# A routed mixture-of-experts kernel: six token groups instead of eight ahead of the first expert tile, a second tile table at eight counted groups, and two tiles beside each later group and beside the last routing

## The chip, the cores and the metric

The kernel runs on one core of one Trainium2 chip. The metric is the device time of one execution in microseconds (us). Engines go by the names of the profile: PE is TensorE, DVE is VectorE, ACT is ScalarE, POOL is GpSimd, SP is SyncE, which here only issues DMAs. "q" behind a name is an engine's queue.

## What is computed

```python
x = x + _L0_gnn_ref(_layernorm(x), adj, gnn_weight, gnn_bias)     # x: 64 x 128 x 256, adj: 128 x 128
x = x + _L0_ffn_ref(_layernorm(x), Wg, bg, W1, W3, W2)            # 8 experts, 256 -> 512 -> 256

def _L0_ffn_ref(...):
    logits = xt @ Wg + bg
    top_vals, top_idx = top_k(logits, 2)
    top_probs = softmax(top_vals)
    # each token: the sum over its two experts of prob * ((silu(xt @ w1) * (xt @ w3)) @ w2)
```

There are 8192 tokens. Each expert product is made of three float16 products (high by high, high by low, low by high).

## The kernel before

**Phase 1** goes over 16 groups of 512 tokens. For a group n, PE multiplies by the adjacency (`z`, L1223) and by the weight (`gnn`, L1238 and L1240), ACT moves the result of `z` out (`take_z`, L631), DVE adds the input (`residual`, L845) and takes the statistics, ACT normalises (L649) and makes the high halves of the rows (`high_parts`, L660), POOL makes the low halves (`low_parts`, L488), PE turns the rows and multiplies by the router (`finish`, L1253 and L1271), DVE picks two experts (`route`) and works out the places (`places`), and POOL writes each row twice to a table in DRAM, sorted by expert (`scatter`, eight indirect DMAs, L499). `finish`, `route` and `scatter` of a group come in the step of the next group, or the one after.

**Phase 2** goes over 71 tiles of 256 rows, all of one expert each. SP loads a tile transposed (`load_tile`, `xt`, L395, and the small `xr`, L400); PE makes four pairs of up products (L1356); ACT takes the silu (L610); DVE multiplies (`hid`, L1077) and makes low halves (L1063); PE makes the down products of the tile before (`down`, L1328); DVE scales them (`scale_y`, L1100), and POOL adds them to the output by two indirect DMAs (`add`, L534). DVE's `take_target` (L1057) of tile i waits until the add of tile i-2 has landed, and POOL's add of a tile waits until the add before it has landed.

**The two phases overlap.** A tile can be loaded once it is full. At a count of 6 groups at least 17 tiles are sure to be full (6 x 4 - 7), and `early_table` on DVE works out which (their rows, weights and experts: `tile_row`, `tile_weights`, `tiles_ready`). Steps 0 to 7 handle one group each (`lead_step`), steps 8 to 14 a group and two tiles, step 15 ("last") only group 15, and step 16 ("end") only its routing. The remaining tiles follow (`tiles_after`): tiles 14 to 16, then from tile 17 a loop of two, whose table (`late_table` and `located`) DVE makes beside tiles 14 to 16. Before tile 17 is loaded, SP stores blank rows behind each expert's last row (`pad_rows`, eight DMAs, L435).

**The lead steps also prepare the weights.** Steps 1 to 4 square them for a norm; from step 4 on they are cut into float16 halves, one pair of experts a step (q = 0 to 3). A pair has six pieces of 128 x 1024. ACT makes the high half of each (`cut_weights`, L686), DVE the low half of five (`low_weights`, L971), POOL that of the sixth in two instructions (L510, L515). The halves of a piece overwrite the weights of the expert before, so ACT's piece waits until the low half of that expert's same piece is made (`w_low`, `w_low_pool`):

```python
LOW_MADE = {0: DVE_PIECES - 1, 1: DVE_PIECES, 3: DVE_PIECES + 1, 4: DVE_PIECES + 2, 5: DVE_PIECES + 3}
...
if piece != 2:
    act.wait_ge(w_low, (n - FIRST_CUT) * DVE_PIECES + LOW_MADE[piece])
elif not is_first(n, FIRST_CUT + 1):
    act.wait_ge(w_low_pool, n - FIRST_CUT)
```

Every engine works through its instructions in the order in which they are written, with semaphores between the engines; there is no scheduler. PE's first tile waits for all weights.

Of the kernel before, what the change touches and what calls it, by code (L numbers as in the profile page):

```python
# [14 lines left out]
P = 128  # L15
# [26 lines left out]
def build(nc, x, adj, gnn_w, gnn_b, wg, bg, w1, w3, w2, out):  # L42
# [33 lines left out]
    FIRST_CUT = SQUARES  # L76
    assert HC * D == PIECE and PAIR * SQUARES == E and PAIR * CUTS == E and FIRST_CUT + CUTS == LEAD + 1
    INTERLEAVED = PER_STEP * (NG - 2 - LEAD)
    assert (NG - LEAD) % 2 == 1 and INTERLEAVED < EARLY and (NT - EARLY) % 2 == 0
# [5 lines left out]

    DVE_LINKS = {"cut": 36, "tiles": 36}
# [10 lines left out]
    with ExitStack() as ctx:  # L97
# [80 lines left out]
        full = sb("full", [P, E], F32)  # L178
# [121 lines left out]
        def phase1_steps(engine, step, between, steps=None):  # L300

            def pairs(n0, n1, kind):

                base = steps.at + steps.done if steps is not None else 0
                with engine.Fori(0, (n1 - n0) // 2) as i:  # L310
                    for k in range(2):
                        if steps is not None:
                            steps.restart(i * (2 * DVE_LINKS[kind]) + (base + k * DVE_LINKS[kind]))
                        step(i * 2 + (n0 + k), (n0 + k) % 2, kind)
                        assert steps is None or steps.done == DVE_LINKS[kind], (kind, steps.done)
                if steps is not None:
                    steps.restart(base + (n1 - n0) * DVE_LINKS[kind])
# [4 lines left out]
            pairs(FIRST_CUT + 1, LEAD, "cut")  # L322
            step(LEAD, LEAD % 2, "cut")
            between()
            step(LEAD + 1, (LEAD + 1) % 2, "tiles")
            step(LEAD + 2, (LEAD + 2) % 2, "tiles")
            pairs(LEAD + 3, NG - 2, "tiles")
            step(NG - 2, (NG - 2) % 2, "tiles")
            step(NG - 1, (NG - 1) % 2, "last")
            step(NG, NG % 2, "end")  # L330
# [5 lines left out]
        def tiles_after(engine, tile, after={}):  # L336


            for i in range(INTERLEAVED, EARLY):
# [3 lines left out]
            with engine.Fori(0, (NT - EARLY) // 2 - 1) as i:  # L343
                for k in range(2):
                    tile(i * 2 + (EARLY + k), (EARLY + k) % 2)
# [44 lines left out]

# [1074 lines left out]
```

## Time and profile before

| | |
|---|---|
| median of 3 runs | 863.07 us (862.66 to 867.12) |
| the profiled execution | 864.95 us, span of its instructions 863.2 us |
| PE busy | 750.2 us (87% of the span) |
| DVE, ACT, POOL busy | 561.3, 420.1, 421.1 us |
| mean granted clock of PE | 0.932 |

The span runs from the first to the last instruction; the execution is 1.75 us longer. PE is the engine with the most work; where it is idle, another engine or a DMA is late.

### The profile page before, as it was taken

The page shows a single profiled execution, that of the slowest core. Times are in us where ns is not written, and L with a number is a line of the kernel's source. Part 1 is how long each engine was busy: PE and PEld are TensorE (multiplying, and loading weights), DVE is VectorE, ACT ScalarE, POOL GpSimd, SP SyncE. Part 2 cuts the span into 40 slices and gives each one's busy share as a digit, 9 for nine tenths or more (in the row PEclk, how much of TensorE's full clock was granted, in tenths as well). Part 3 has the DMA queues.
Part 4 walks back from the last instruction along what each step waited for, and adds up shares of the span by engine and source line. Part 5 has one row for each costly group of instructions (what it writes and reads, how often), then busy time and mean ns, then how long its engine had stood idle before and what let it go on. Part 6 is the DMA issues. An engine that isn't in the chain of part 4 may idle for free. (4 is left out here: it accounts for less than half of the span.)

```text
span 863.2 us, 23445 instructions
## 1 busy us (share of the span) xinstructions
PE 750.2 (87%) x6460; PEld 636.5 (74%) x6461; DVE 561.3 (65%) x2041; ACT 420.1 (49%) x1010; POOL 421.1 (49%) x365
## 2 busy tenths in 40 slices
PE   4688456689999999859699999999999999999992
PEld 3455344467777878748588888888888888888881
DVE  5667798876778777745565655665565556655651
ACT  3657676446566676632334434443444344434431
POOL 2247677537655666666334334433443344334433
PEclk9889676689999999969799999999999999999997
DMA  6983333346355564526454445445544444455433
GB/s 235 331 289 116 99 100 99 99 117 159 91 115 118 128 146 106 93 71 196 66 72 68 55 74 74 67 57 73 74 64 59 74 74 61 62 74 74 61 50 37
DMA packets 149662, 88.08 MB, mean 102 GB/s; under 512 B 100209, under 2 KB 141298, under 8 KB 149618
## 3 DMA queue, kind: packets, MB, share of 16 engines
q1 hardware_dynamic: 122866, 51.08, 25.0%
q0 software_dynamic: 26752, 36.46, 23.3%
q8 instruction: 22, 0.36, 0.2%
q14 instruction: 22, 0.18, 0.1%
HBM read 21.89 MB, written 47.00 MB: 80 GB/s over the span
## 5 line engine op out<-in xcount | busy, mean ns | idle before, releaser
L1356 PE MATMUL bank<-xt,weights 128*128 128x256 f16 x3408 | 391.5, 275 | 8.7 <-DMA xt<-routed 8.2
L1356 PEld LDWEIGHTS bank<-xt,weights 128*128 x3408 | 335.4, 99 | 51.7 <-issue 9.3
L534 POOL DMA_INDIRECT out_dram<-y,target x142 | 222.6, 1568 | 302.8 <-DVE y L1100 260.3
L610 ACT ACTIVATE silu<-bank,silu_scale 128x256 f32<-128x256 f32 x284 | 134.1, 472 | 220.3 <-PE bank L1356 203.2
L1328 PE MATMUL bank<-weights,shared 128*128 x1704 | 197.8, 273 | 0.8 <-DVE shared L1063 0.3
L1328 PEld LDWEIGHTS bank<-weights,shared 128*128 128x128 f16 x1704 | 165.8, 98 | 22.6 <-issue 3.1
L600 ACT CAST shared<-shared 128x256 f16<-128x256 f32 x284 | 113.5, 400 | 93.8 <-DVE shared L1077 93.8
L499 POOL DMA_INDIRECT routed<-rows,slot_index x128 | 130.6, 1020 | 58.2 <-issue 58.2
L1077 DVE SCALAR_TENSOR_TENSOR shared<-bank,up_scale,silu 128x256 f32<-128x256 f32 x284 | 131.7, 481 | 37.4 <-ACT silu L610 34.6
L1063 DVE TENSOR_TENSOR shared<-shared 128x256 f16<-128x256 f32 x284 | 121.6, 428 | 15.5 <-ACT shared L600 1.9
L1057 DVE CAST target<-staged 128x2 uint32<-128x2 int32 x71 | 12.1, 170 | 146.0 <-DMA out_dram<-y,target 146.0
L1240 PE MATMUL bank<-gw_sb,zt 128*128 128x256 f32 x256 | 85.3, 463 | 0.0
L488 POOL TENSOR_TENSOR rows<-xn,rows 128x256 f16<-128x256 f32 x64 | 51.0, 952 | 69.8 <-ACT rows L660 69.6
L1100 DVE TENSOR_SCALAR y<-bank,gate 128x256 f32<-128x256 f32 x142 | 62.1, 479 | 5.4 <-PE bank L1328 5.4
L1240 PEld LDWEIGHTS bank<-gw_sb,zt 128*128 128x128 f32 x256 | 50.5, 219 | 14.5 <-issue 3.3
L1223 PE MATMUL bank<-adj_t,xn 128*128 128x128 f32 x256 | 43.2, 309 | 3.5 <-ACT xn L592 3.5
L1238 PE MATMUL bank<-bias,ones 3*128 3x256 bf16 x64 | 19.3, 302 | 30.9 <-ACT zt L631 25.3
L845 DVE TENSOR_TENSOR h<-bank,xg 128x256 f32<-128x256 f32 x64 | 26.5, 420 | 29.6 <-PE bank L1240 29.6
L1223 PEld LDWEIGHTS bank<-adj_t,xn 128*128 128x128 f32 x256 | 41.1, 221 | 6.2 <-issue 3.6
L1238 PEld LDWEIGHTS bank<-bias,ones 3*128 3x128 bf16 x64 | 5.9, 92 | 45.0 <-ACT zt L631 25.7
L631 ACT COPY zt<-bank 128x256 f32<-128x256 f32 x64 | 22.7, 367 | 31.4 <-PE bank L1223 31.1
L649 ACT ACTIVATE xn<-h,shift,inv_std 128x256 f32<-128x256 f32 x64 | 35.0, 591 | 5.0 <-DVE shift L835 5.0
(143 smaller groups left out, 564.3 us busy)
## 6 DMA issues: line engine op xcount, KB each, us to landing
weights<-in_L_ffn_W_dram SPq DMA_DIRECT2D x24, 512.0 KB, 7.8
xg<-in_x_dram SPq DMA_DIRECT2D x16, 512.0 KB, 5.2
out_dram<-h SPq DMA_DIRECT2D x16, 512.0 KB, 3.5
out_dram<-y,target POOLq DMA_INDIRECT x142
routed<-pad_rows SPq DMA_DIRECT2D x8, 264.0 KB
routed<-rows,slot_index POOLq DMA_INDIRECT x128
xt<-routed SPq DMA_TRANSPOSE x71, 3.8
xr<-routed SPq DMA_DIRECT2D x71, 8.0 KB
```

What stands on the lines that cost most here:

```text
L488: nc.gpsimd.tensor_tensor(rows16[:, par, t, D:2 * D], xn2[:, par, t, :], rows16[:, par, t, 0:D], ALU.subtract).then_inc(low_ready, 1)
L499: pool.indirect_dma_start(routed, bass.IndirectOffsetOnAxis(ap=slot_index[:, par, k, t:t + 1], axis=0), rows[:, par, t, :], None).then_inc ...
L534: pool.indirect_dma_start(out, bass.IndirectOffsetOnAxis(ap=target[:, par, c:c + 1], axis=0), y[:, par, c, :], None, compute_op=ALU.add).t ...
L600: nc.scalar.copy(hh[:, par, 0, hc, :], hid[:, hc, :]).then_inc(hid_high, 1)
L610: nc.scalar.activation(silu[:, hc % 2, :], bank[hc][:, 0:TILE], ACT.Silu, scale=silu_scale[:, 0:1]).then_inc(silu_ready, 1)
L1063: nc.vector.tensor_tensor(hh[:, par, 1, hc, :], hid[:, hc, :], hh[:, par, 0, hc, :], ALU.subtract).then_inc(hid_low, 1)
L1077: nc.vector.scalar_tensor_tensor(hid[:, hc, :], bank[hc][:, TILE:2 * TILE], up_scale[:, 0:1], silu[:, hc % 2, :], ALU.mult, ALU.mult).then ...
L1100: scaled = nc.vector.tensor_scalar(y[:, par, c, :], y_bank(i, par, c), gate[:, par, c:c + 1], None, ALU.mult)
L1223: mm = nc.tensor.matmul(bank[t % 2][:, c * P:(c + 1) * P], xn[:, par, t, c * P:(c + 1) * P], adj_t[:, :], start=True, stop=True)
L1240: mm = nc.tensor.matmul(o, zt[:, t % 2, c * P:(c + 1) * P], gw_sb[:, c, :], start=False, stop=(c == KC - 1))
L1328: mm = nc.tensor.matmul(y_bank(i, par, c), hh[:, par, a, hc, c * P:(c + 1) * P], halves[:, bass.ds(w + ((4 + b) * PIECE + hc * D), D)], st ...
L1356: mm = nc.tensor.matmul(bank[hc][:, side * TILE:(side + 1) * TILE], halves[:, bass.ds(w + ((2 * side + a) * PIECE + k * HID + hc * P), P)] ...
```

## The change

The counts that set the schedule: lead steps are now 0 to 5, the first table is made from 4 groups (at least 9 full tiles), a second one (`mid_table`) from 8 groups (at least 25), and every step from 6 to 15 has two tiles, as has step 16. All 22 tiles 0 to 21 lie in these steps. The four weight pairs are cut in steps 4 and 5, two in each. Loops over groups are written out. On SP the blank rows are stored ahead of tile 24's load.

```diff
-    LEAD = 7
+    LEAD = 5
     ROUTED = LEAD - 1
     EARLY = ROUTED * PER_GROUP - (E - 1)
+    COUNTED = 8
+    MID = COUNTED * PER_GROUP - (E - 1)
...
-    INTERLEAVED = PER_STEP * (NG - 2 - LEAD)
+    INTERLEAVED = PER_STEP * (NG - LEAD)
+    CUT_IN = {SQUARES: (0, 1), SQUARES + 1: (2, 3)}
...
+            for n in range(LEAD + 1, NG):
+                step(n, n % 2, "tiles")
+                if n == COUNTED:
+                    recount()
             step(NG, NG % 2, "end")
...
 # SP, load_tile
+                if isinstance(i, int) and i == EARLY:
+                    sp.wait_ge(tiles_ready, 2)
+                    for q in range(2):
+                        sp.wait_ge(scattered[q], 16 * TOP * G * COUNTED // 2)
...
 # POOL, step
                 if kind == "end":
                     low_parts(n - 1, 1 - par)
-                    scatter(n - 2, par)
+                    add(*early(n - 1, 1 - par, 1))
                     scatter(n - 1, 1 - par)
-                    add(INTERLEAVED - 1, (INTERLEAVED - 1) % 2)
+                    add(*early(n, par, 0))
+                    add(*early(n, par, 1))
                     return
...
 # ACT, lead_step
                 if kind == "cut":
-                    cut(0)
+                    cut(0, 0, 1)
                 take_z(n, 2)
                 if kind == "cut":
-                    cut(1)
+                    cut(0, 2, 3)
...
+                if kind == "cut":
+                    cut(0, 4, 5)
                 normalise1(n + 1, 1 - par)
...
 # DVE, lead_step
                 if kind == "cut":
-                    low(0)
+                    low(0, 0, 1)
...
                 residual(n, par, range(2, G))
+                if kind == "cut":
+                    low(0, 2, 3)
                 inverse(n, 1, std2_ready, norm2_ready, X_SCALE)
...
+                    low(0, 0, 1, 2, 3, 4)
+                else:
+                    low(0, 4)
+                low(1, 0, 1, 2, 3, 4)
...
 # DVE
+                if kind == "end":
+                    inverse(n - 1, 1, std2_ready, norm2_ready, X_SCALE)
+                    tile(*early(n, par, 0), before_y=lambda: take_rows(n - 1))
+                    route(n - 1, 1 - par)
+                    tile(*early(n, par, 1), midway=lambda: places(n - 1, 1 - par))
...
+            def mid_table():
+                counted(2, TURN, 0)
+                remaining()
+                shared_out(MID - EARLY, left)
+                located(EARLY, MID, coef, first[:, 0:1])
+                given_out(MID - EARLY, left)
...
+            late_table()
+            tiles_after(dve, tile, {INTERLEAVED: lambda: located(MID, NT, coef, first[:, 0:1])})
...
 # PE, step
                 if kind == "end":
+                    a, a_par = early(n, par, 0)
+                    b, b_par = early(n, par, 1)
+                    tile(a, a_par)
+                    w = weights_of(b)
+                    pe.wait_ge(hid_ready, a * HC + 2)
                     finish(n - 1, 1 - par)
+                    tile(b, b_par, w, midway=lambda: picks_before(n - 1, 1 - par))
+                    counts(NG, TURN)
```

How the instructions stand, at three places.

ACT in a lead step with a cut, from the first root of the step on. L686 (now L674) is a piece of the cut, L631 (now L618) is `take_z`, L660 (now L647) `high_parts`, L592 (now L579) the first normalisation. Before, step 6:

```order
L585 ACTIVATE std<-mean_var 128x4 [waits stats1_ready]
L660 CAST rows<-xn 128x256 [waits xn2_ready,scattered0]
L660 CAST rows<-xn 128x256 [waits xn2_ready]
L686 ACTIVATE weights<-weights,w_scale 128x1024 [waits w_low]
L631 COPY zt<-bank 128x256 [waits gnn_ready,z_ready]
L686 ACTIVATE weights<-weights,w_scale 128x1024 [waits w_low]
L660 CAST rows<-xn 128x256 [waits xn2_ready,scattered0]
L660 CAST rows<-xn 128x256 [waits xn2_ready]
L631 COPY zt<-bank 128x256 [waits gnn_ready,z_ready]
L592 ACTIVATE xn<-xg,shift,inv_std 128x256 [waits norm1_ready]
```

The same stretch of the changed kernel, step 5:

```order
L572 ACTIVATE std<-mean_var 128x4 [waits stats1_ready]
L647 CAST rows<-xn 128x256 [waits xn2_ready,scattered0]
L647 CAST rows<-xn 128x256 [waits xn2_ready]
L674 ACTIVATE weights<-weights,w_scale 128x1024 [waits w_low] x2
L618 COPY zt<-bank 128x256 [waits gnn_ready,z_ready]
L674 ACTIVATE weights<-weights,w_scale 128x1024 [waits w_low_pool]
L674 ACTIVATE weights<-weights,w_scale 128x1024 [waits w_low]
L647 CAST rows<-xn 128x256 [waits xn2_ready,scattered0]
L647 CAST rows<-xn 128x256 [waits xn2_ready]
L618 COPY zt<-bank 128x256 [waits gnn_ready,z_ready]
L674 ACTIVATE weights<-weights,w_scale 128x1024 [waits w_low] x2
L579 ACTIVATE xn<-xg,shift,inv_std 128x256 [waits norm1_ready]
```

Six pieces instead of two now stand ahead of the first normalisation, and two of them stand ahead of a `high_parts` and a `take_z`.

POOL at the end of phase 1. L534 (now L523) is `add`, L499 (now L487) `scatter`, L488 (now L476) `low_parts`. Before, steps 15 and 16 and the first add behind them:

```order
L488 TENSOR_TENSOR rows<-xn,rows 128x256 [waits high_ready] x8
L499 DMA routed<-rows,slot_index 67840x264 [waits low_ready,places_ready]
L499 DMA routed<-rows,slot_index 67840x264 x7
L499 DMA routed<-rows,slot_index 67840x264 [waits low_ready,places_ready]
L499 DMA routed<-rows,slot_index 67840x264 x7
L534 DMA out_dram<-y,target 8448x256 [waits target_ready,y_ready,y_added]
L534 DMA out_dram<-y,target 8448x256
```

The changed kernel, from the add of tile 18, the last of step 15, to that of tile 20:

```order
L523 DMA out_dram<-y,target 8448x256 [waits target_ready,y_ready,y_added]
L523 DMA out_dram<-y,target 8448x256
L476 TENSOR_TENSOR rows<-xn,rows 128x256 [waits high_ready] x4
L523 DMA out_dram<-y,target 8448x256 [waits target_ready,y_ready,y_added]
L523 DMA out_dram<-y,target 8448x256
L487 DMA routed<-rows,slot_index 67840x264 [waits low_ready,places_ready]
L487 DMA routed<-rows,slot_index 67840x264 x7
L523 DMA out_dram<-y,target 8448x256 [waits target_ready,y_ready,y_added]
L523 DMA out_dram<-y,target 8448x256
```

One group is scattered behind the last `low_parts` instead of two, and an add stands between.

DVE between steps 8 and 9 of the changed kernel, where before nothing stood between the `gate` of a tile (its L1080) and the next group's first `residual` (its L824). The first eight of the new instructions:

```order
L1080 TENSOR_SCALAR gate<-tanh,y_scale 128x2 [waits tanh_ready]
L989 COPY count<-bank 128x8 [waits counts_ready]
L993 TENSOR_SCALAR count_i<-count 128x8 [waits table_step]
L994 TENSOR_SCALAR count_i<-count_i 128x8 [waits table_step]
L996 CAST whole<-count_i 128x8 [waits table_step]
L1000 TENSOR_TENSOR left<-whole,first 128x8 [waits table_step]
L1001 TENSOR_TENSOR coef<-whole,first 128x8
L959 TENSOR_TENSOR upto<-up_to,left 128x64 [waits table_step]
L961 TENSOR_REDUCE ends<-upto 128x8 [waits table_step]
```

In all 21 small instructions were put there.

## Rows read from the trace of the kernel before

**Rows 1.** The page: the span, and PE's busy share in 40 slices, in tenths.

```profile
span 863.2 us, 23445 instructions
...
PE   4688456689999999859699999999999999999992
```

**Rows 2.** Stages: length, busy us of each engine (instructions), granted clock, DMA share, GB/s.

```profile
92.10:116.20 24.10, 13.56 (x86) 10.20 (x84) 20.12 (x67) 17.64 (x29) 14.47 (x14) 0.65 0.21 68
...
332.60:358.00 25.40, 24.68 (x228) 20.83 (x227) 19.77 (x85) 17.17 (x40) 17.01 (x17) 1.00 0.54 102
358.00:382.50 24.50, 13.14 (x123) 10.10 (x121) 11.38 (x52) 13.79 (x27) 16.46 (x19) 0.75 0.33 88
382.50:408.50 26.00, 25.96 (x222) 22.33 (x222) 13.96 (x66) 7.43 (x20) 17.61 (x17) 0.91 0.63 184
...
434.70:838.20 403.50, 403.50 (x3698) 361.50 (x3697) 242.23 (x767) 166.83 (x459) 159.25 (x102) 1.00 0.47 67
```

**Rows 3.** Groups by line and form, 92.1 to 166 us: busy, mean ns, idle before.

```profile
L499 POOL DMA_INDIRECT routed<-rows,slot_index x28 | 31.4, 1123 | 15.2 <-issue 15.2
L686 ACT ACTIVATE weights<-weights,w_scale 128x1024 f16<-128x1024 f32 x24 | 26.3, 1136 | 1.3 <-DVEq L964 1.3
L971 DVE SCALAR_TENSOR_TENSOR weights<-weights,w_scale 128x1024 f16<-128x1024 f32 x20 | 24.9, 1283 | 3.3 <-ACT weights L686 3.3
...
L510 POOL TENSOR_TENSOR weights<-weights,w_scale 128x1024 f32<-128x1024 f32 x4 | 7.6, 1898 | 4.4 <-ACT weights L686 4.4
L515 POOL TENSOR_TENSOR weights<-weights 128x1024 f16<-128x1024 f32 x3 | 6.4, 2127 | 0.5 <-POOL weights L510 0.5
```

**Rows 4.** ACT, order of time: start, duration, instruction, idle before; the first cuts.

```profile
92.62 4.26 ACT L686 ACTIVATE weights<-weights,w_scale 128x1024 f16<-128x1024 f32 x4 [1.29 <-DVEq L964]
...
98.76 2.17 ACT L686 ACTIVATE weights<-weights,w_scale 128x1024 f16<-128x1024 f32 x2
```

**Rows 5.** DVE in order of time: lead step 5, the first table.

```profile
101.13 1.40 DVE L824 BATCH_NORM_STATS2 stats<-xg 128x6 f32<-128x256 f32 x4
...
103.40 1.93 DVE L818 TENSOR_SCALAR mean_var<-mean_var 128x4 f32<-128x4 f32 x1
...
110.72 1.28 DVE L971 SCALAR_TENSOR_TENSOR weights<-weights,w_scale 128x1024 f16<-128x1024 f32 x1
...
165.19 0.16 DVE L1012 COPY count<-bank 128x8 f32<-128x8 f32 x1
...
172.44 0.25 DVE L870 SCALAR_TENSOR_TENSOR logits<-bank,logit_scale,bg_sb 128x32 f32<-128x32 f32 x1
```

**Rows 6.** PE in order of time: tile 0, group 15's rows, tiles 14 and 17.

```profile
180.13 6.49 PE L1356 MATMUL bank<-xt,weights 128*128 128x256 f16 x48
...
371.39 1.03 PE L1253 MATMUL bank<-ident,rows 128*128 128x128 f16 x8 [6.25 <-POOL rows L488]
...
382.54 5.02 PE L1356 MATMUL bank<-xt,weights 128*128 128x256 f16 x24 [0.45 <-issue]
...
416.88 7.54 PE L1356 MATMUL bank<-xt,weights 128*128 128x256 f16 x48 [8.21 <-DMA xt<-routed]
```

**Rows 7.** DVE at 256 us: the first residual of a step with tiles.

```profile
256.42 0.42 DVE L845 TENSOR_TENSOR h<-bank,xg 128x256 f32<-128x256 f32 x1 [1.42 <-PE bank L1240]
```

**Rows 8.** POOL, in order of time, around 357 us: scatter, last add, next low halves.

```profile
356.28 1.00 POOL L499 DMA_INDIRECT routed<-rows,slot_index  x1 [1.98 <-issue]
...
368.44 1.57 POOL L534 DMA_INDIRECT out_dram<-y,target  x1 [0.30 <-issue]
369.47 3.10 POOL L488 TENSOR_TENSOR rows<-xn,rows 128x256 f16<-128x256 f32 x4
```

**Rows 9.** DVE: the wait for the add's landing beside tile 15.

```profile
407.93 0.17 DVE L1057 CAST target<-staged 128x2 uint32<-128x2 int32 x1 [7.61 <-DMA out_dram<-y,target]
```

**Rows 10.** SP's queue: blank rows, then tile 17's load.

```profile
395.29 9.84 SPq L435 DMA_DIRECT2D routed<-pad_rows  x8
413.04 1.34 SPq L395 DMA_TRANSPOSE xt<-routed  x1
```

More of the change, by code:

```diff
@@ L298, in build, with phase1_steps @@
         half_y = sem("half_y")
[L300 to L317, printed above, removed]
+        def phase1_steps(step, between, recount):
             for n in range(SQUARES):
@@ L321, in phase1_steps @@
             step(SQUARES, SQUARES % 2, "scales")
-            pairs(FIRST_CUT + 1, LEAD, "cut")
-            step(LEAD, LEAD % 2, "cut")
+            for n in range(SQUARES + 1, LEAD + 1):
+                step(n, n % 2, "cut")
             between()
[L325 to L329, printed above, removed]
+            for n in range(LEAD + 1, NG):
+                step(n, n % 2, "tiles")
+                if n == COUNTED:
+                    recount()
             step(NG, NG % 2, "end")
@@ L336, in tiles_after @@
         def tiles_after(engine, tile, after={}):
-            for i in range(INTERLEAVED, EARLY):
+            for i in range(INTERLEAVED, MID):
                 tile(i, i % 2)
@@ L414, in step @@
                     load_weights(n + 1)
-                if kind == "tiles":
+                if kind in ("tiles", "end"):
                     for k in range(PER_STEP):
@@ L426, in first_tiles @@
                 load_tile(1, 1)
-            phase1_steps(sp, step, first_tiles)
-            for i in range(INTERLEAVED + 2, EARLY):
-                load_tile(i, i % 2)
+            phase1_steps(step, first_tiles, lambda: None)
             sp.wait_ge(pad_at_ready, 1)
@@ L436, in _ @@
                              pad_rows[:, :, :]).then_inc(pads_stored, 16)
+            for i in range(INTERLEAVED + 2, MID):
+                load_tile(i, i % 2)
             sp.wait_ge(pads_stored, 16 * E)
@@ L562, in step @@
                     scatter(n - 2, par)
[L563 to L564 removed]
+                for q in CUT_IN.get(n, ()):
+                    low_weights(q)
             def stored(groups):
@@ new lines, in early_table @@
+            def early_table():
+                table.link(nc.vector.memset(first[:, :], 0.0))
+                counted(1, SUM, 0)
+                shared_out(EARLY, whole)
+                located(0, EARLY, whole, 0.0)
+                given_out(EARLY, whole)
+            def mid_table():
[4 more added lines that the diff above has]
+                given_out(MID - EARLY, left)
@@ L1111, in lead_step, with low @@
             def lead_step(n, par, kind):
-                def low(*pieces):
-                    if kind in ("scales", "cut"):
-                        low_weights(n, pieces)
+                def low(k, *pieces):
+                    if n in CUT_IN:
+                        low_weights(CUT_IN[n][k], pieces)
                 def square(k):
```

200 lines of the change are left out of this document (79 added, 121 removed).

## The prediction

> **What bounds the kernel now.** I read the page first: in a span of 863.2 us PE is nearly full from the tenth slice on and 40 to 80% busy before, with dips at slices 18 and 20 [rows 1]. The table of stages puts bounds to that. From 434.7 to 838.2 us PE is never idle: 3698 matmuls at 72 to a tile are 51.4 tiles, 7.86 us each [rows 2]. There only less work would help, and the change takes none away. A step with a group and two tiles takes 25.4 us with PE busy for 24.7, so a group costs 25.4 - 15.7 = 9.7 us when it shares a step [rows 2]. A lead step takes 24.1 us with PE busy for 13.6 at a clock of 0.65; DVE, busy for 20.1, is the fullest engine [rows 2]. Group 15 alone takes 24.5 us with PE busy for 13.1 [rows 2]. Then come the idle times in order of time: PE waits 6.25 us for POOL's low halves of group 15 and 8.21 us for the transposed load of tile 17 [rows 6]. So the change trades in three places: two lead steps against two shared ones, the lone group 15, and the stall at tile 17.
>
> **1. Lead steps.** Pairs 2 and 3 of the weights move into steps 4 and 5; what counts is when the chain of cuts lets DVE reach the first table, which it does at 165.19 us now [rows 5]. A piece takes ACT about 1.07 us (four in 4.26), DVE 1.25, and POOL's share 1.9 + 2.1, or 4.2 with its gaps [rows 3, 4].
> Step 4: pair 0 as now, ACT done with it at 98.76 + 2.17 = 100.9 [rows 4]. Pair 1: two pieces to 103.1; the third waits for POOL (101.1 + 4.2 = 105.3); four pieces from there to 109.7, DVE's last low half at 110.3. DVE turned to step 5 at 101.13 [rows 5], so +9.2.
> Step 5: DVE comes to its first low half 9.6 us behind the statistics (110.72 - 101.13) [rows 5], at 119.9. ACT meanwhile has three pieces of pair 2 done and stands before the fourth, which needs that low half: 121.2 instead of 118.6. Behind it in ACT's queue are the second `high_parts` and the last `take_z`, so they, PE's last `gnn`, DVE's last residual and POOL's scatter of group 3 are all late; this is the new wait. Last `take_z` 123.4, DVE's statistics behind the last `gnn` 127.5 (4.1 for matmuls at the low clock and five small operations, an estimate), two low halves 130.0; ACT's sixth piece 129.9, then normalisation, row copy and root to 133.1; DVE's fifth low half 135.6; ACT's pair 3, two pieces and the second normalisation, to 138.8. Its third piece waits for POOL: low halves of the rows 124.3, the scatter's eight DMAs at 1.12 + 0.3 each [rows 3] with 1.4 ahead of them to 137.1, its cut of pair 2 to 141.3. Four pieces to 145.7, DVE's last to **146.3**.
> The table starts 18.9 us earlier. A memset and one more small operation take 0.3 back: **-18.6**. The bounds: if moved pieces only added their own 1.25 on DVE, two removed steps would save 2 x (21.35 - 6.25) = 30 (21.35 is a third of 101.13 to 165.19) [rows 3, 5]; were each handoff from ACT to DVE in line, 2.4 a piece, steps 4 and 5 would be 5 and 9 longer than I have them, and 4 would be left.
>
> **2. Second table.** 21 small DVE instructions between steps 8 and 9. The first table with 20 of them took 172.44 - 165.19 = 7.25, of which some 3.4 were waits beside POOL's cut [rows 5]; here POOL has none, so 4.1. DVE now waits 1.42 us for PE before the step's first residual [rows 7], and as long again before the second, which hides part. The rest comes to PE through the statistics, ACT and POOL as late rows: **+2.3** (0 to 6).
>
> **3. Groups beside tiles.** Ten such steps instead of seven. The first seven keep their times in order (the early ones are somewhat longer), the other three cost 25.4 each [rows 2]: **+76.2**. The lone group goes: **-24.5** [rows 2].
>
> **4. The last step.** It has two tiles and the routing of group 15 and no products of a group, so by PE's work it would take 15.7 + 2.5. But POOL's low halves for it stand behind the add of tile 18 in the queue, just as now those of group 14 stand behind that of tile 12: that add's second half is issued at 368.44 and the low halves follow at 369.47 to 372.57 [rows 8], 11.5 to 14.6 us behind the step's start, and PE gets the first rows at 371.39, +13.4, whether it had tiles to do in between or not [rows 6]. The tile fills 7.9 of these. Turning, row copies and router: tile 21 at +17.2 (estimate). PE ran tile 14 behind such a gap at half speed at first, 5.02 us for 24 matmuls that take 2.8 [rows 6]: +2.2. The step: 17.2 + 7.9 + 2.2 = **+27.3**.
>
> **5. Tiles behind it.** 49 instead of 57: 8 x 7.86 = **-62.9**. The slow start of tile 14 (2.2), tile 17's wait (8.2) and slow start (7.54 against 5.4: 2.1) go: **-12.5** [rows 6].
>
> **6. What is late next.** Tile 17 waited for the table, which waited in DVE's queue behind `take_target`, 7.61 us for an add to land at 407.9 [rows 9]: POOL had two groups to scatter first. Now one is left. In the last step the places are ready about +23.5 and the scatter runs +24.5 to +34.5 (some 10 for eight: now the scatter starts at 356.28 and the add behind it issues its second half at 368.44 [rows 8]); the add of tile 20 lands about +41, and only then DVE goes on to target 22, the table and tile 23's products, first at +45.7. PE, which began tile 22 at +27.3, has done that and tile 23 by +43.1 and wants it: **+2.5**. SP: eight blank-row DMAs take its queue 9.84 us [rows 10] and now stand ahead of tile 24's load; from +29.8 they end at +39.6, the load is issued at +40.3 and lands 3.84 us later (413.04 to 416.88 [rows 6, 10]), +44.2. It is covered by DVE's wait; without that it would cost 1.
>
> **Sum:** -18.6 + 2.3 + 76.2 - 24.5 + 27.3 - 62.9 - 12.5 + 2.5 = -10.2, a span of 853.0 us. The execution was 1.75 longer than its span and the median 1.9 under that execution, so **853 us**. A measurement of this kernel can tell about 0.5% (4.3 us) from no change.
>
> **A rule that speaks against it.** DVE's L818, an operation on 4 elements, took 1.93 us at 103.40, up to the end of POOL's cut [rows 5]; no low half of DVE ran beside one. In step 4 the changed kernel puts pair 1's first two low halves beside POOL's pair 0. By the sum above they run there. The Trainium skill ("SBUF — State Buffer", "SBUF: two separate sides") says that DVE and GpSimd share a port pair under an exclusive lock, which a DVE operation with two SBUF inputs also wants against a GpSimd operation that reads SBUF. By that rule they would wait to 105.3 and step 4 would end 1.1 us later: 854 instead of 853.
>
> **The rivals.**
> A, *no stall in the last step*: POOL gets to its low halves early, as with the scatter done sooner. Then -9.1 for the step and -2.5 behind it: 841. Against it, POOL's order is fixed and PE's step is no longer than POOL's. 1 in 10.
> B, *a tighter chain of cuts*: handoffs or half-clock products cost step 5 another 5 to 13 us: 858 to 866. For it: five new waits of ACT, each with other work queued behind; against it: DVE's wait for ACT is only 3.3 us for 20 pieces now [rows 3]. 15 in 100.
> C, *slower*: the cut of a pair goes fully in line through the three engines (5 x 2.4 + 1.1 + 4.2 = 17.3 a pair), since neither DVE nor POOL gets on while the other runs. Steps 4 and 5 would be about 19 and 15 longer: 887. It decides once some 14.7 of these 34 us come, 867.4. Against it, the pieces now follow each other at 1.07 and 1.25 us. 6 in 100.
> D, *late rows in every shared step*: the two lead steps saved return since an engine other than PE sets the pace of the shared steps. POOL is busy 17.0, DVE 19.8 of 25.4 [rows 2]: against it. The step would need 1 us more ten times: 863. 7 in 100.
>
> **How the numbers follow.** My forecast has 62 in 100, with 847 to 858 as its own range (item 1 -23 to -15, item 2 0 to +6, item 6 0 to +5, not all at one end). A lies below, B and D above. With no more than 2 in 10 left out: 844 to 862. Faster by over 0.5% (under 858.8): the forecast, A and a little of B, 0.75. Within: most of B and D, 0.18. Slower: C and the end of B, 0.07.
>
> **What would show it.** Lead steps: DVE's first table at 146 us, tile 0 at 161.5, ACT idle before the fourth piece of pair 2 and the third of pair 3. Shared steps 25 to 26 us from the fourth on, a step of 27 to 28 behind the second table. In the last step PE idle for 5 to 6 us before the rows of group 15, released by POOL. Tile 24 waiting 2 to 3 us for DVE's products, not for a load. The prediction is wrong if the table starts after 155, if the last step takes 18, or if the shared steps are longer than 26.

## The result, and the profile after

The changed kernel took **860.38 us** (median of nine runs, 855.39 to 863.68), the kernel before 865.80 in nine (862.66 to 868.01): a ratio of 0.9927, 95% interval 0.9904 to 0.9949, 0.7% faster. The forecast was 853.0. The profiled execution, 863.68 us with a span of 861.9, is the longest of the nine; the shortest has a span of 853.5 at a mean granted clock of 0.937 against 0.930. So 3.3 us of its distance from the forecast belong to that execution. Of the 7.4 us that are left up to the median, 2.7 lie in the base of the forecast: it put the median of before 1.9 under its profiled execution, by three runs (863.07), and over nine runs the median is 865.80, 0.85 above that execution. The same sum of steps on that base gives 855.6; the other 4.8 us lie in the steps.

The page, the span and PE's slices, in tenths:

```profile
span 861.9 us, 22907 instructions
...
PE   5687343698989999999877999999999999999991
```

The two dips of before [rows 1] have run together, slices 20 to 22: the wait for the rows of group 15 and the wait at tile 24. Stages, with the columns of [rows 2]: lead step 5, the rest up to tile 0, one shared step, the last step, tiles 22 to 24, and the tiles alone.

```profile
94.80:136.40 41.60, 12.68 (x89) 9.50 (x85) 31.51 (x75) 27.59 (x38) 24.09 (x20) 0.60 0.21 69
136.40:162.10 25.70, 11.98 (x47) 8.46 (x45) 24.17 (x67) 10.11 (x16) 9.15 (x5) 0.63 0.12 27
318.90:344.40 25.50, 24.61 (x228) 20.87 (x227) 19.85 (x85) 17.05 (x40) 16.46 (x16) 1.00 0.56 128
421.40:447.50 26.10, 20.02 (x191) 17.02 (x189) 13.98 (x61) 12.75 (x31) 17.17 (x17) 0.87 0.41 79
447.50:480.00 32.50, 26.54 (x220) 22.50 (x219) 18.34 (x63) 9.74 (x27) 15.98 (x13) 0.89 0.68 144
480.00:836.30 356.30, 356.30 (x3267) 319.12 (x3265) 213.22 (x678) 146.43 (x405) 139.97 (x90) 1.00 0.47 67
```

Lead step 5 went from 24.1 to 41.6 us at a granted clock of 0.60, most of it at the lower of the two levels, 1.2 of 2.4 GHz; a shared step and the tiles alone are as before. PE in order of time: start, duration, instruction, idle before.

```profile
162.08 6.53 PE L1344 MATMUL bank<-xt,weights 128*128 128x256 f16 x48
...
199.10 0.48 PE L1257 MATMUL bank<-wg,rows_t 128*128 128x8 f16 x12 [1.72 <-DVE rows_t L843]
199.44 5.28 PE L1344 MATMUL bank<-xt,weights 128*128 128x256 f16 x24
...
228.93 4.45 PE L1344 MATMUL bank<-xt,weights 128*128 128x256 f16 x24
...
244.85 0.27 PE L1224 MATMUL bank<-bias,ones 3*128 3x256 bf16 x1 [1.56 <-DVE h L824]
...
248.18 6.16 PE L1344 MATMUL bank<-xt,weights 128*128 128x256 f16 x48
...
434.98 2.19 PE L1239 MATMUL bank<-ident,rows 128*128 128x128 f16 x16 [5.56 <-POOL rows L476]
...
438.30 4.02 PE L1344 MATMUL bank<-xt,weights 128*128 128x256 f16 x24
...
447.54 5.40 PE L1344 MATMUL bank<-xt,weights 128*128 128x256 f16 x48
455.40 5.40 PE L1344 MATMUL bank<-xt,weights 128*128 128x256 f16 x48
469.38 8.13 PE L1344 MATMUL bank<-xt,weights 128*128 128x256 f16 x48 [5.96 <-DVE shared L1070]
479.97 2.24 PE L1344 MATMUL bank<-xt,weights 128*128 128x256 f16 x19
```

Against [rows 6]: tile 0 starts 18.1 us sooner; the wait for group 15's rows is still there, 5.56 us after 6.25; the wait of 8.21 us at tile 17 is gone, and tile 24 waits 5.96 us for DVE, starts at the lower clock (8.13 us where 5.40 do), and tile 25 follows it after 10.59 instead of 7.86. From 199 to 254 us three stretches of tile matmuls ran in part at the lower level: 5.28 and 4.45 where 2.78 is full speed, 6.16 where 5.40 is. Why tile 24 waited stands in DVE's, POOL's and SP's rows:

```profile
464.74 0.17 DVE L1050 CAST target<-staged 128x2 uint32<-128x2 int32 x1 [9.68 <-DMA out_dram<-y,target]
...
465.76 0.53 DVE L970 TENSOR_REDUCE tile_expert<-past 128x46 f32<-128x368 f32 x1
...
468.65 0.87 DVE L1070 SCALAR_TENSOR_TENSOR shared<-bank,up_scale,silu 128x256 f32<-128x256 f32 x2
```

```profile
458.12 1.58 POOL L523 DMA_INDIRECT out_dram<-y,target  x1 [0.30 <-issue]
```

```profile
450.04 9.31 SPq L422 DMA_DIRECT2D routed<-pad_rows  x8
460.21 1.39 SPq L384 DMA_TRANSPOSE xt<-routed  x1
```

POOL issued tile 20's add until 459.70; it landed at 464.74, 5.04 us later. DVE stood there for 9.68 us, longer than at the same place in [rows 9], then found the last tiles' places (465.76 to 468.5), and only then made tile 23's products. The blank rows and tile 24's transposed load ran in those microseconds.

By the forecast's items, in this execution: PE began lead step 5 2.7 us later, at 94.79 instead of 92.08, which is a matter of the execution (the other profiled runs with six groups in the lead have 92.6 to 97.4); the lead from there to tile 0 is 20.8 shorter (forecast 18.6); tile 0 to the last step took 259.3 us (177.9 before, + 76.2 + 2.3 forecast: 256.4), +2.9; the last step 26.1 (27.3), -1.2; the wait and the slow start at tile 24 cost 8.7 (2.5), +6.2; the remainder is +0.5. 2.7 - 2.2 + 2.9 - 1.2 + 6.2 + 0.5 = 8.9 over 853.0.

### The profile page after: what moved, and what is told of

It is laid out like the page before. It is cut to its first block and busy times, and to the rows that moved or that the text cites. A ratio compares the mean times of both kernels' runs of the same rounds, so it can differ in the third digit from the quotient of the medians.

```text
span 861.9 us, 22907 instructions
## 1 busy us (share of the span) xinstructions
PE 745.7 (87%) x6457; PEld 634.2 (74%) x6462; DVE 562.7 (65%) x2063; ACT 427.4 (50%) x1019; POOL 419.9 (49%) x365
## 3 DMA queue, kind: packets, MB, share of 16 engines
q1 hardware_dynamic: 122866, 51.08, 25.4%
## 5 line engine op out<-in xcount | busy, mean ns | idle before, releaser
L523 POOL DMA_INDIRECT out_dram<-y,target x142 | 222.0, 1563 | 284.5 <-DVE y L1093 240.8
L487 POOL DMA_INDIRECT routed<-rows,slot_index x128 | 127.4, 996 | 60.2 <-issue 59.9
L1056 DVE TENSOR_TENSOR shared<-shared 128x256 f16<-128x256 f32 x284 | 125.6, 442 | 16.0 <-ACT shared L587 2.5
L476 POOL TENSOR_TENSOR rows<-xn,rows 128x256 f16<-128x256 f32 x64 | 52.6, 1029 | 73.1 <-ACT rows L647 73.1
L1226 PE MATMUL bank<-gw_sb,zt 128*128 128x256 f32 x256 | 81.1, 444 | 0.0
L1226 PEld LDWEIGHTS bank<-gw_sb,zt 128*128 128x128 f32 x256 | 48.2, 209 | 13.4 <-issue 2.2
L824 DVE TENSOR_TENSOR h<-bank,xg 128x256 f32<-128x256 f32 x64 | 26.7, 420 | 34.9 <-PE bank L1226 34.8
L1209 PE MATMUL bank<-adj_t,xn 128*128 128x128 f32 x256 | 43.3, 310 | 3.5 <-ACT xn L579 3.5
L618 ACT COPY zt<-bank 128x256 f32<-128x256 f32 x64 | 23.0, 368 | 38.3 <-PE bank L1209 37.6
```

Source lines behind the costliest of these rows:

```text
L476: nc.gpsimd.tensor_tensor(rows16[:, par, t, D:2 * D], xn2[:, par, t, :], rows16[:, par, t, 0:D], ALU.subtract).then_inc(low_ready, 1)
L487: pool.indirect_dma_start(routed, bass.IndirectOffsetOnAxis(ap=slot_index[:, par, k, t:t + 1], axis=0), rows[:, par, t, :], None).then_inc ...
L523: pool.indirect_dma_start(out, bass.IndirectOffsetOnAxis(ap=target[:, par, c:c + 1], axis=0), y[:, par, c, :], None, compute_op=ALU.add).t ...
L1056: nc.vector.tensor_tensor(hh[:, par, 1, hc, :], hid[:, hc, :], hh[:, par, 0, hc, :], ALU.subtract).then_inc(hid_low, 1)
L1209: mm = nc.tensor.matmul(bank[t % 2][:, c * P:(c + 1) * P], xn[:, par, t, c * P:(c + 1) * P], adj_t[:, :], start=True, stop=True)
L1226: mm = nc.tensor.matmul(o, zt[:, t % 2, c * P:(c + 1) * P], gw_sb[:, c, :], start=False, stop=(c == KC - 1))
```

## The experiments

Theory 1: the wait at tile 24 was mis-sized because the blank rows and a transposed load lay over the landing of an add. Its rival: it is DVE's order, whatever the DMAs do. Theory 2: moving the border between lead and shared steps is worth nothing by itself (-18.6 + 50.8 - 31.4 for two groups, +0.8). Where nothing else is said, each edit is made in the changed kernel; in brackets is the median of before in the same batch, and then the ratio to it. Medians of two batches are not measured side by side: where the ratios do not part them, the text says so.

**Tile 24 loaded ahead of the blank rows** (SP).

```
+            for i in range(INTERLEAVED + 2, MID): load_tile(i, i % 2)
             sp.wait_ge(pad_at_ready, 1)
...
-            for i in range(INTERLEAVED + 2, MID): load_tile(i, i % 2)
```

> The changed kernel, but SP loads tile 24 ahead of the eight blank-row DMAs (the old order of the two). In the changed kernel the add of tile 20 lands 5.0 us behind its last issue, where adds near it take 2.2 to 2.9, and PE waits 6.0 us ahead of tile 24. Theory 1, the add is held up by the transposed load of tile 24 that now starts just behind it: the add lands about 2 us sooner, PE's wait is about 4 us, the kernel 2 us or a little more faster than the changed one. Theory 2, it is held up by the blank rows: they now run 1.7 us later, further into the add, so the landing takes 5 us or more and the wait stays at 6 or grows. Time of the changed kernel is about 860.

859.71 us (865.98; 0.9934, 0.9909 to 0.9959). The add landed 3.27 us behind its issue (456.40 to 459.67), PE waited 4.19 us: both as theory 1 said. The gain of 2 us that it also said did not come; 0.7 us is not to be told from nothing. Part of the reason is that 5.04 us was a long landing: in three runs further down with the same two DMAs beside this add, it landed in 3.66 to 4.20 us.

**The places found ahead of the target of tile 22** (DVE; a hook ahead of `take_target`).

```
+                before_target()
                 take_target(i, par)
...
-            tiles_after(dve, tile, {INTERLEAVED: lambda: located(MID, NT, coef, first[:, 0:1])})
+            def tile_or_table(i, par):
+                if is_first(i, INTERLEAVED + 1):
+                    tile(i, par, before_target=lambda: located(MID, NT, coef, first[:, 0:1]))
+                else:
+                    tile(i, par)
+
+            tiles_after(dve, tile_or_table)
```

> The changed kernel, but DVE makes the last table (located) ahead of the take_target of tile 22, while it waits for the add of tile 20 anyway, and not behind it. If PE's wait ahead of tile 24 is DVE's chain (add landed, target, scaled y, table, tile 23's products), the table's 2.8 us leave it: the wait falls from 6.0 to about 3, and with it perhaps the half-speed start of tile 24 (2.7 us); the kernel is 3 to 5 us faster than the changed one. If the load of tile 24 is what PE would wait for next (issued 460.2, lands about 464), nothing more is hidden there, since it is there by then. Rival: another wait ends last and the gain is under 1 us.

857.27 us (865.98; 0.991, 0.9881 to 0.9939), 3.1 under the changed kernel by the medians, with intervals of the ratios that overlap. PE:

```profile
468.66 5.49 PE L1351 MATMUL bank<-xt,weights 128*128 128x256 f16 x48 [2.12 <-DVE shared L1070]
```

A wait of 2.12 us and no slow start behind it: the 2.7 us of slow start at tile 24 came with the longer wait. Some 1.4 us of the 3.8 by which the wait is shorter are a quicker landing in this execution (3.67 us instead of 5.04, though the load was issued just as close behind the add), the rest is the order on DVE. So theory 1 and its rival each hold a part, and the order is the part that an edit can take out.

**Blank rows held back too**, until tile 20's add has landed; tile 24 loaded first.

```
             sp.wait_ge(pad_at_ready, 1)
+            sp.wait_ge(y_added, 21 * 32)
```

> SP loads tile 24 first, and the blank rows wait until the add of tile 20 has landed. Theory 1 (the transposed load of tile 24 was what slowed the add; without it the add landed in 3.3 us): holding the blank rows back gives the add little more, it lands in 2.7 to 3.3 us, PE's wait ahead of tile 24 is 3.5 to 4.2 us, and the time is that of the kernel that only loads first, 859 to 860, or 1 us above if tile 25's load comes late behind the blank rows. Theory 2 (the blank rows' own packets slow it too): the add lands in 2.0 to 2.4 us, and PE's wait falls to about 3 us.

863.22 us (866.60; 0.9957, 0.9930 to 0.9983). With neither DMA beside it the add issued until 459.13 had landed at 461.42:

```profile
461.42 0.17 DVE L1051 CAST target<-staged 128x2 uint32<-128x2 int32 x1 [6.37 <-DMA out_dram<-y,target]
```

```profile
466.06 7.08 PE L1345 MATMUL bank<-xt,weights 128*128 128x256 f16 x48 [2.67 <-DVE shared L1071]
...
478.92 3.32 PE L1345 MATMUL bank<-xt,weights 128*128 128x256 f16 x19 [3.15 <-DMA xt<-routed]
```

2.29 us alone. With blank rows beside it and no load within its landing, the add took 3.27 us (tile 24 loaded first) and 2.95 in the kernel before (404.98 to 407.93, with blank rows until 405.13), so the blank rows do slow it, against the first theory here. With the transposed load issued 0.5 to 2.0 us behind the add as well, the five profiled runs with six groups in the lead have 3.66, 3.67, 3.73, 4.20 and 5.04, the three with eight groups 3.01, 3.13 and 3.29: how much the load adds differs from run to run, from nearly nothing to 1.8 us. The wait moved to tile 25's load (3.15 us), which the held rows delayed, and both waits have a slow start of 1.7 us behind them; as a whole the edit gained nothing.

**Rows of group 15 before the add of tile 18** (POOL; that add goes from the end of step 15 to the last step), turned rows before tile 20's target (DVE).

```
                 if kind == "end":
                     low_parts(n - 1, 1 - par)
+                    add(*early(n - 1, 1 - par, 0))
                     add(*early(n - 1, 1 - par, 1))
...
-    tile(*early(n, par, 0), before_y=lambda: take_rows(n - 1))
+    tile(*early(n, par, 0), before_target=lambda: take_rows(n - 1))
```

> In the last step POOL makes the low halves of group 15's rows before the add of tile 18, and DVE takes the turned rows before the target of tile 20. Theory: PE's wait for the rows of group 15 (5.56 us) was POOL's queue, whose two adds stood ahead; it falls to 2.5 to 3.5 us, the routing comes that much sooner, and the time falls by 1 to 3 us against the changed kernel. Rival: the adds of tiles 18 to 20 move back by as much, the take of tile 20's target waits longer, and what is won ahead of the rows comes back ahead of tile 24: no change beyond 1 us.

857.30 us (866.60; 0.9899, 0.9863 to 0.9934), 3.1 under the changed kernel by the medians (the intervals overlap here too), by another way than I said:

```profile
425.92 0.61 PE L1242 MATMUL bank<-ident,rows 128*128 128x128 f16 x8 [1.80 <-DVE shared L1072]
427.27 0.62 PE L1242 MATMUL bank<-ident,rows 128*128 128x128 f16 x8 [0.74 <-POOL rows L476]
...
436.47 0.18 PE L1268 MATMUL bank<-picks,before 128*128 128x32 bf16 x1 [3.03 <-DVE picks L872]
...
462.40 7.08 PE L1347 MATMUL bank<-xt,weights 128*128 128x256 f16 x48 [3.11 <-DVE shared L1072]
```

The wait for the rows is gone, but DVE then waits for the moved add (4.58 us), PE for DVE's picks (3.03 us), and the step is 27.3 us long instead of 26.1. What was won lies behind it: from tile 22 to tile 24 18.99 us instead of 21.84.

**Second table doubled**, by 21 copies of 8 columns, each waiting for the one before.

```
                 counted(2, TURN, 0)
+                for _ in range(21):
+                    table.link(nc.vector.tensor_copy(expert_tmp[:, 0, :], count[:, :]))
```

> The changed kernel with 21 more small copies in line on DVE in the second table, about 4.2 us of DVE. My prediction passed 2.3 of the table's 4.1 us to PE. If DVE's slack in that step was 1.8 and the table has used it up, all 4.2 reach PE: step 9 becomes 33 instead of 29.0, and the whole is 4 us slower unless POOL's slack in later steps gives some back. Rival: the second table is hidden and the longer step 9 is a slow start of PE's clock: then step 9 stays within 1 us of 29.

866.28 us (865.98; 1.0006, 0.9980 to 1.0031), +5.9; step 9 took 34.3 instead of 29.0 us, with PE waiting 6.89 us for DVE's residual. On top of the table DVE has no slack left there.

**Second table spread**: its 16 later links in step 9's first tile, behind three of its quarters.

```
                     if hc >= 1:
                         low(hc - 1)
+                    behind(hc)
```

Here `behind` makes `remaining` and `shared_out` at 0, `located` at 1 and `given_out` at 2.

> The changed kernel with the second table cut in three: the reading of the counts stays behind step 8, the other 16 links stand behind the first three quarters of step 9's first tile, where VectorE waits 0.78, 0.85 and 0.84 us for ScalarE. Theory: PE's wait of 1.56 us for DVE's residual goes, step 9 takes 26.5 to 27.5 instead of 28.2 to 29.0, and the time falls by 1 to 2 us against the changed kernel. Rival: the links take 3.6 us against 2.5 of waits, and the rest delays the turned rows: no change beyond 0.7 us.

861.12 us (865.91; 0.9944, 0.9919 to 0.9968): no gain. PE's wait moved to the row copies behind the tile, and step 9 took 30.7 us:

```profile
254.22 0.81 PE L1264 MATMUL bank<-wg,rows_t 128*128 128x8 f16 x24 [2.85 <-ACT rows_t L626]
```

**Eight groups in the lead, new order inside the steps.**

```
-    LEAD = 5
-    CUT_IN = {SQUARES: (0, 1), SQUARES + 1: (2, 3)}
+    LEAD = 7
+    CUT_IN = {SQUARES + q: (q,) for q in range(4)}
...
-                    if n in CUT_IN:
+                    if n in CUT_IN and k < len(CUT_IN[n]):
```

> The changed kernel with LEAD = 7: eight lead steps with one pair of weights each and 17 tiles in the first table as before, but the later parts of the change kept: second table at eight groups, two tiles beside each group from 8 on and beside the last routing, so 18 tiles in phase 1. By my sum the lead part saves 18.6 to 20.8 us and its two groups beside tiles cost 2 x 9.7 = 19.4 us, so it is worth nothing: this kernel should be within 2 us of the changed one, and all of the gain comes from the lone group and the last step. Rival: the lead part carries the gain, and this one is 5 us or more slower, near the kernel before.

867.58 us (865.98; 1.0012, 0.9983 to 1.0041), 7 slower than forecast. Lead steps 5 to 7 took 32.8, 24.8 and 24.8 us against 24.1, 22.5 and 21.8 before. Its profiled execution is the longest of its twelve (872.19; the shortest 861.30). It was no clean undo: it keeps the changed kernel's order, in which two pieces stand where one stood ahead of ACT's `take_z`.

**Eight groups in the lead, old order**: the same with one piece ahead of `take_z` and one behind it, two before and two after the second normalisation; on DVE `low(0, 0)` ahead of the residual and the other four at the end, as before.

```
                 if kind == "cut":
-                    cut(0, 0, 1)
+                    cut(0, 0)
                 take_z(n, 2)
                 if kind == "cut":
-                    cut(0, 2, 3)
+                    cut(0, 1)
...
-                cut(1, 2, 3, 4, 5)
+                cut(0, 4, 5)
```

> Eight groups ahead of the first tile, one pair cut per step in the order of the kernel before, the rest of the change kept (second table, tiles beside every later group, joint end step). Theory: the shorter lead saved about 20.8 us (88.0 to 67.3 from step 5 to tile 0), and two more groups beside tiles cost two shared steps of 25.4 less four lone tiles of about 7.9, 19.3 us; so moving the border between lead and shared steps is worth next to nothing, and this kernel stands within 2 us of the changed one (858 to 862), with tile 0 near 183 and the table made near 166. Rival: the packing of two pairs into a step is what gained, and the time goes back to that of the kernel before (865 or more) although the cuts are in their old order.

**854.63 us** (853.00 to 855.40 in five; 866.60; 0.9857, 0.9818 to 0.9897): 5.8 under the changed kernel. Neither theory nor rival came: with the border between lead and shared steps where it was before, the kernel is faster than with the border of the changed one; the intervals of the two ratios are just clear of each other. It is 13.0 under the run before it, from which only the order inside the lead steps differs; from step 5 to tile 0 the two took 98.8 and 87.7 us. Its steps 9, 10 and 11, the second table in the first of them:

```profile
200.80:228.30 27.50, 24.93 (x229) 20.87 (x227) 23.34 (x106) 17.06 (x40) 18.07 (x18) 1.00 0.54 127
228.30:253.60 25.30, 24.56 (x227) 20.80 (x226) 19.59 (x85) 17.17 (x40) 16.91 (x17) 1.00 0.62 127
253.60:279.10 25.50, 24.74 (x228) 20.87 (x227) 19.91 (x85) 17.17 (x40) 17.06 (x17) 1.00 0.55 127
```

78.3 us with the table, against 82.9 without one in the same three steps of before (28.6, 27.2, 27.1), of which 1.3 are a stretch at the lower clock.

**The same with the table doubled**, by the 21 copies of the other run.

> Eight groups ahead of the first tile in the old order, as in the run before, and the second table with 21 more copies (4.9 us in the other run that doubled it). In that order the table lies behind the first shared step, whose successor waits anyway (28.6 us in the kernel before without the table, 27.5 with it). Theory: the table is hidden there, 27.5 us for the step after it becomes at most 29.5, and the time rises by at most 2 us over 854.6. Rival: it is paid in full here too, as behind group 8 of the changed kernel (+5.3 in the step, +5.9 in the time): 33 us for the step and 860.

862.18 us (865.91; 0.9943, 0.9921 to 0.9966), +7.5; the step took 34.1 us. What room there was took one table, not two.

**The 21 copies behind step 6** of the changed kernel, the first shared step; its table stays where it was.

```
                     tile(*early(n, par, 1), midway=lambda: places(n - 1, 1 - par))
+                    if n == LEAD + 1:
+                        for _ in range(21):
+                            table.link(nc.vector.tensor_copy(expert_tmp[:, 0, :], count[:, :]))
```

> The changed kernel with 21 small copies in a chain (the length of a second table, 5.3 us in step 9 where they were added to the table) on VectorE behind step 6, the first shared step. Theory (the steps right behind the lead wait for POOL's queue, which catches up while PE stands for VectorE: with eight groups in the lead the table lies there, and the three steps took 27.5, 25.4 and 25.4 instead of 28.6, 27.2 and 27.0): the copies are mostly absorbed, steps 7 and 8 together rise from 54.6 (28.0 and 26.6, or 58.9 with the stretches at half clock) by at most 2, and the median by at most 2 us over 860.4. Rival: they are paid in full, step 7 takes 31 to 33, and the time is 864 to 866.

860.90 us (864.24; 0.9958, 0.9934 to 0.9982): within 0.5 us of the changed kernel, by the ratios 2.7 with intervals that overlap. Steps 7, 8 and 9:

```profile
177.50:206.90 29.40, 26.34 (x227) 21.70 (x226) 23.39 (x106) 17.26 (x40) 17.98 (x18) 0.94 0.54 120
206.90:233.40 26.50, 24.90 (x227) 20.90 (x226) 19.59 (x85) 17.17 (x40) 17.08 (x17) 1.00 0.60 123
233.40:261.00 27.60, 24.95 (x229) 21.05 (x228) 22.98 (x106) 17.06 (x40) 16.87 (x17) 1.00 0.54 119
```

83.5 us with the copies. Without them the changed kernel's profiled run took 87.9, and the kernel with the edited last step, equal up to there and at full clock, 82.8; two more such kernels have 84.4 and 86.6. So by the profiles the copies cost 0.7 us or less here. In step 9 they cost 5.3, but there they came on top of the table, so the two runs do not compare the two places alone. In POOL's rows one sees whose turn it was: without the copies POOL makes group 6's low halves right behind its adds (192.71, no wait) and PE waits 0.93 us for them; with them POOL is there early and waits for ACT:

```profile
193.20 0.67 POOL L476 TENSOR_TENSOR rows<-xn,rows 128x256 f16<-128x256 f32 x1 [0.83 <-ACT rows L647]
```

That does not yet explain the length of the steps: the kernel with the edited last step has POOL's rows as without the copies (192.78, no wait, PE waiting 0.92 us) and still took only 82.8.

**The three edits of the end together**, in the changed kernel and in the one with eight groups and the old order.

> All three together: the last tiles' places found before tile 22's target, tile 24 loaded ahead of the blank rows, POOL's low halves before the add of tile 18. Expected from the parts (3.1 us for the places, 0.7 to 1 for the load, 1 to 3 for the order, the first two overlapping): 854 to 857. Rival: once the wait ahead of tile 24 is gone (2.1 us left with the places alone) the other two have nothing left to give, 857.

> Eight groups in the lead in the old order, with the three edits of the end: places of the last tiles before tile target, tile 20 loaded ahead of the blank rows, POOL's low halves before the add. The run with eight groups had 854.6 with a wait of 3.5 us ahead of the tile that the add holds up and 5.6 for the rows of group 15; the same three edits took 5 us off the changed kernel. Theory: the parts are independent, 849 to 851.5. Rival: PE then waits for something else at the end (the next DMA), 853 or more.

855.42 us (866.60; 0.9864, 0.9812 to 0.9916; 5.0 under the changed kernel, with intervals that still just overlap) and **851.84 us** (849.53 to 854.42 in five; 865.91; 0.9837, 0.9808 to 0.9866), the fastest of all. In the latter PE stood still only once more behind its wait for the picks of group 15, for tile 25's load, which comes behind the blank rows:

```profile
403.35 0.18 PE L1263 MATMUL bank<-picks,before 128*128 128x32 bf16 x1 [2.98 <-DVE picks L865]
...
426.10 5.40 PE L1342 MATMUL bank<-xt,weights 128*128 128x256 f16 x48
...
466.88 5.41 PE L1342 MATMUL bank<-xt,weights 128*128 128x256 f16 x48 [1.32 <-DMA xt<-routed]
```

The two differ by 3.6 us, the way the border would have it, but their intervals overlap, and their ends are not quite alike: with eight groups the same loop loads tiles 20 to 24 ahead of the blank rows, which then run only from 450.03 on.

**The border and the clock, told apart.** Six profiled runs are the changed kernel up to step 12. From the start of step 5 to that of step 12, less 7.86 us for each of the four tiles that six groups in the lead have done more by then, they took 192.7 (changed kernel), 190.8 (blank rows held), 189.9 (places first), 189.2 (tile 24 loaded first), 186.8 (three edits) and 186.5 us (edited last step). The last two show a granted clock of 1.00 from tile 0 to step 12, the others 0.95 to 0.98, with 2.0 to 5.0 us of slow tile matmuls. The two kernels with eight groups and the old order took 183.8 and 183.6, the kernel before 188.7. So some 3 us at full clock belong to the border together with the order of the cuts that goes with it, and what comes on top of them is the lower clock, which is there in four executions of six.

## Why the prediction was too low, by its own steps

**Item 6 is the term that was mis-sized.** Mechanism and place were right (DVE waits for the add of tile 20, then makes the places, then tile 23's products; the load is covered), the size was 8.7 us instead of 2.5 in the profiled execution, and 5.1 to 7.2 in three other runs that leave this place as it is (waits of 3.74, 4.64 and 5.11 us, slow starts of 1.3, 2.2 and 2.1). These are, in this order, the table spread, the table doubled and the copies behind step 6:

```profile
469.34 6.72 PE L1351 MATMUL bank<-xt,weights 128*128 128x256 f16 x48 [3.74 <-DVE shared L1075]
...
470.88 7.59 PE L1346 MATMUL bank<-xt,weights 128*128 128x256 f16 x48 [4.64 <-DVE shared L1072]
...
465.01 7.52 PE L1347 MATMUL bank<-xt,weights 128*128 128x256 f16 x48 [5.11 <-DVE shared L1070]
```

Of the 6.2 us too many, 2.7 are the slow start behind the wait of 5.96 us; I had put such a price on tiles 14 and 21, not on 24. 2.3 are DVE's: its products of tile 23 let PE go on 48.0 us into the step instead of 45.7, nearly all of it because the add landed at +43.3 instead of +41. The forecast took the landing about as in the kernel before, 2.95 us, where blank rows lay beside the add too, but no transposed load. It named the load that comes to lie there, and priced its place in SP's queue, not what it does to the add. The other 1.1 or so are no loss, but the 1.2 of item 4 again: PE was ready at +42.0 instead of +43.1.

**The base** was 2.7 us too low, as said above: three runs did not give the median of before.

**Items 1 and 3 were nearly right, and hid what another border gives.** The lead fell by 20.8 us, the table of the lead began at 147.43 for 146.3, tile 0 at 162.08 for 161.5, though steps 0 to 4 ended 2.7 later. ACT's waits came where they were forecast, but for the one of pair 3 for POOL: POOL's scatter began at 125.99, right behind the low halves, and it was through in time. They do not make the prediction too low: from tile 0 to the last step the forecast has 256.4 us, and the kernel with the edited last step, without a slow stretch there, took 252.9. Yet putting two groups back into the lead gained 5.8 us, where the sum gives 0.8 for it. I took the first seven shared steps over from before and put the table on top in step 9. In the kernel with eight groups the table stands in the first step behind the lead's border, whose steps are long anyway (28.6, 27.2, 27.1, where a later one takes 25.4 [rows 2]), and is more than absorbed: the three steps are shorter with it than without. At group 8 of a lead of six it comes later, and step 9 is 1 to 2 us longer for it. So the second table has no price of its own, but what the steps around it leave over. That its place makes the whole difference is argued, not shown: no run moved the table of the changed kernel to step 6.

**Item 2** was about right at its place: step 9 took 28.2 to 29.0 us where 27.0 was the step without it.

**Item 3's excess** of 2.9 us is no more than the lower clock in three stretches, 2.5 + 1.7 + 0.8 = 5.0 us, against 1.3 in before's one (4.03 for 24 matmuls at 217.30); the runs of one kernel differ by it.

**Item 4** was 26.1 for 27.3, with the wait for POOL as forecast; **item 5** holds, as the tiles at 7.86 us do.

**The rule on the shared port.** POOL's cut took 2.88 us beside DVE's low halves and 2.13 alone, DVE's five low halves 8.95. The first two of these took 2.08 and 3.13 us, the other three 1.24 each as alone, and DVE was through with pair 1 at 113.65, 2.7 of them the late start of the step: 110.95 for the 110.3 of the sum:

```profile
105.88 2.88 POOL L504 TENSOR_TENSOR weights<-weights 128x1024 f16<-128x1024 f32 x1 [0.18 <-POOL weights L498]
...
115.58 2.13 POOL L504 TENSOR_TENSOR weights<-weights 128x1024 f16<-128x1024 f32 x1 [0.18 <-POOL weights L498]
```

```profile
104.70 8.95 DVE L951 SCALAR_TENSOR_TENSOR weights<-weights,w_scale 128x1024 f16<-128x1024 f32 x5 [0.79 <-ACT weights L674]
```

POOL's two operations ended at 105.70 and 108.76, and DVE's first two low halves each 1.08 us behind one of them, at 106.78 and 109.84. The trace agrees with the rule of the Trainium skill ("SBUF — State Buffer", "SBUF: two separate sides") that the two engines shut each other out; it is worth 0.7 us here, not 1.1.

Of the rivals, A and C did not come. B asked for a step 5 that was 5 to 13 us longer; it was not. D asked for 1 us in every shared step; from step 10 on they took 25.3 to 26.1.

What stays open: why exactly the steps behind the lead's border are long. POOL's queue is seen to be late there and early once PE has stood, but no run took work off POOL alone. Why the lower clock comes in some executions and not in others is open too: the five runs with eight groups and the old order lie within 2.4 us where the changed kernel's nine spread over 8.3, but with the end edited too they lie over 4.9. And the order inside the cut steps, worth 13.0 us in a lead of eight, was not tried in a lead of six.

## What to carry to other kernels

Price a transfer's landing together with whatever the change puts beside it, not only the queue that issues it, and when a wait is forecast price the slow start behind it too. A step that already waits for another queue can absorb added work once: 21 copies cost next to nothing behind the first shared step, and all of themselves where a table stood already, so look at where the work lands before you price it. Undo one part of a change that came out faster: here the part whose own stage got 20.8 us shorter lost 5.8 us over the whole kernel, by the medians. And take the base of a forecast from as many runs as the result will have: three runs put it 2.7 us too low.

## What the runs showed of the hardware

An indirect add into DRAM of two times 128 rows landed 2.29 us behind its issue with no other large DMA, 2.95 and 3.27 beside or just behind eight stores of blank rows, and 3.0 to 5.0 in eight runs with a transposed load issued 0.5 to 2.0 us later on top. A wait of 5.96 us left PE 2.7 us of slow start, one of 3.79 in another run as much, one of 2.67 left 1.7, and one of 2.12 none. And waits of 0.93 and 1.72 us, less than 3 us apart, stood ahead of a stretch of 24 matmuls at half speed (5.28 us) in one execution and ahead of a full-speed one in another with 0.92 and 1.56.
